# The down product's high part against both parts of Wo in one matmul of 512 columns

## What was changed

In all batches but the last, one matmul takes the high part of the product against Wo's high and low parts, 512 columns, into a whole bank of PSUM; the low part against Wo's high part adds to the first half. ScalarE copies the second half to SBUF, and VectorE adds the first half to it. The four chunks then need four banks of their own: the second shared chunk moves to `spare` and the second expert chunk to `front`, which the next batch's h product uses, with waits for that. The gate reads row 0 of the summed chunks. The last batch keeps three matmuls of 256 columns.

```diff
-            return down[0][:, c, :] if net == SHARED else (down[1], spare)[c][:, 0, :]
+            return ((down[0], spare), (down[1], front))[net][c]
...
-                    pool.wait_ge(row_done, 2 * b + i + 1)
-                    nc.gpsimd.partition_broadcast(gate_half(gate_in, net), gate_half(gate_row[0:1], net), P
+                    pool.wait_ge((shared_summed, expert_summed)[i][0], b + 1)
+                    nc.gpsimd.partition_broadcast(gate_half(gate_in, net), net_sum[0:1, net, 0, :], P
...
+            def copy_small(b, net, c):
+
+                act.wait_ge((down_shared_ready, down_ready)[net][c], b + 1)
+                if c > 0:
+                    act.wait_ge((shared_summed, expert_summed)[net][c - 1], b + 1)
+                else:
+                    wait(act, (shared_summed, expert_summed)[net][SC - 1], b)
+                nc.scalar.copy(net_small[:, net, :], down_bank(net, c)[:, 1, :]
+                               ).then_inc((shared_small, expert_small)[net][c], 1)
...
-                act.wait_ge(down_shared_ready, SC * b + 1)
-                nc.scalar.copy(gate_half(gate_row, SHARED), down_bank(SHARED, 0)[0:1, :]).then_inc(row_done, 1)
-                act.wait_ge(down_ready[0], b + 1)
-                nc.scalar.copy(gate_half(gate_row, EXPERT), down_bank(EXPERT, 0)[0:1, :]).then_inc(row_done, 1)
+                for net in (SHARED, EXPERT):
+                    if one_part(kind):
+                        act.wait_ge((down_shared_ready, down_ready)[net][0], b + 1)
+                        nc.scalar.copy(net_sum[0:1, net, 0, :], down_bank(net, 0)[0:1, 0, :]
+                                       ).then_inc((shared_summed, expert_summed)[net][0], 1)
+                    else:
+                        copy_small(b, net, 0)
                 if kind != "last":
                     hT_hi(b + 1)
-
                 wait(act, exp_warm_done, b)
                 nc.scalar.activation(act_warm[:, :], ones[:, :], ACT.Exp).then_inc(exp_warm_done, 1)
+                if not one_part(kind):
+                    copy_small(b, SHARED, 1)
                 act.wait_ge(shift_done, b + 1)
                 nc.scalar.activation(lexp[:, :], lshift[:, :], ACT.Exp, accum_out=lsum[:, :]).then_inc(exp_done, 1)
+                if not one_part(kind):
+                    copy_small(b, EXPERT, 1)
...
+            def sum_parts(b, net, c):
+
+                dve.wait_ge((shared_small, expert_small)[net][c], b + 1)
+                nc.vector.tensor_tensor(net_sum[:, net, c, :], down_bank(net, c)[:, 0, :], net_small[:, net, :], ALU.add
+                                        ).then_inc((shared_summed, expert_summed)[net][c], 1)
...
+                        sum_parts(b, net, 0)
...
+                    sum_parts(b, SHARED, 1)
                 dve.wait_ge(exp_done, b + 1)
...
-                    dve.wait_ge(down_shared_ready, SC * (b + 1))
-                    nc.vector.scalar_tensor_tensor(out=part[:, c, :], in0=down_bank(SHARED, c), scalar=wgt[:, 1:2],
+                    if one_part(kind):
+                        dve.wait_ge(down_shared_ready[c], b + 1)
+                        shared = down_bank(SHARED, c)[:, 0, :]
+                    else:
+                        dve.wait_ge(shared_summed[c], b + 1)
+                        shared = net_sum[:, SHARED, c, :]
+                    nc.vector.scalar_tensor_tensor(out=part[:, c, :], in0=shared, scalar=wgt[:, 1:2],
                                                    in1=h_keep[:, c, :], op0=ALU.mult, op1=ALU.add
                                                    ).then_inc(part_done, 1)
                 for c in range(SC):
+                    if one_part(kind):
+                        dve.wait_ge(down_ready[c], b + 1)
+                        expert = down_bank(EXPERT, c)[:, 0, :]
+                    else:
+                        if c > 0:
+                            sum_parts(b, EXPERT, c)
+                        dve.wait_ge(expert_summed[c], b + 1)
+                        expert = net_sum[:, EXPERT, c, :]
                     dve.wait_ge(part_done, SC * b + c + 1)
-                    dve.wait_ge(down_ready[c], b + 1)
                     wait(dve, out_stored[c], 16 * b)
-                    nc.vector.scalar_tensor_tensor(out=out_sb[:, c, :], in0=down_bank(EXPERT, c), scalar=wgt[:, 0:1],
+                    nc.vector.scalar_tensor_tensor(out=out_sb[:, c, :], in0=expert, scalar=wgt[:, 0:1],
                                                    in1=part[:, c, :], op0=ALU.mult, op1=ALU.add
...
+                wait(pe, final_done[1], b - 1)
                 for c in range(SC):
                     last = product_rows(front[:, c, :], c)
...
-                terms = [(f, l, r) for f in range(FC) for l, r in PASSES]
-                for i, (f, l, r) in enumerate(terms):
-                    if kind == "first" and c == 0 and i % (len(terms) // 2) == 0:
+                bank = down_bank(net, c)
+                for f in range(FC):
+                    if kind == "first" and c == 0 and f % FPH == 0:
                         pe.wait_ge(piece_split[WO[f // FPH]], 2 if net == EXPERT else 1)
-                    last = nc.tensor.matmul(down_bank(net, c), prod_split[:, net, l, f, c * P:(c + 1) * P],
-                                            wo_split[:, net, r, f, :], start=i == 0, stop=i == len(terms) - 1)
+                    hi, lo = (prod_split[:, net, l, f, c * P:(c + 1) * P] for l in (HI, LO))
+                    if one_part(kind):
+                        nc.tensor.matmul(bank[:, 0, :], hi, wo_split[:, net, HI, f, :], start=f == 0, stop=False)
+                        nc.tensor.matmul(bank[:, 0, :], hi, wo_split[:, net, LO, f, :], start=False, stop=False)
+                    else:
+                        nc.tensor.matmul(bank[:, :, :], hi, wo_split[:, net, :, f, :], start=f == 0, stop=False)
+                    last = nc.tensor.matmul(bank[:, 0, :], lo, wo_split[:, net, HI, f, :], start=False,
+                                            stop=f == FC - 1)
                 return last
...
-                down_chunk(kind, 0, SHARED).then_inc(down_shared_ready, 1)
+                down_chunk(kind, 0, SHARED).then_inc(down_shared_ready[0], 1)
                 pe.wait_ge(prod_lo_done, TILES * (b + 1))
                 if kind != "first":
                     for k in WO:
                         pe.wait_ge(piece_split[k], b + 2)
                 down_chunk(kind, 0, EXPERT).then_inc(down_ready[0], 1)
                 wait(pe, final_done[1], b)
-                pe.wait_ge(row_done, 2 * b + 1)
-                down_chunk(kind, 1, SHARED).then_inc(down_shared_ready, 1)
+                if kind == "first":
+                    pe.wait_ge(tT_lo_done, 2)
+                down_chunk(kind, 1, SHARED).then_inc(down_shared_ready[1], 1)
+                if kind != "last":
+                    pe.wait_ge(h_done, b + 1)
                 down_chunk(kind, 1, EXPERT).then_inc(down_ready[1], 1)
```

More of the change, by code:

```diff
@@ L92, in conditioned_residual_kernel @@
         g0T_sb = sb("g0T_sb", [P, DC, 2 * D])
-        gate_row = sb("gate_row", [1, 2 * D])
         gate_in = sb("gate_in", [P, 2 * D])
@@ L107, in conditioned_residual_kernel @@
         wgt = sb("wgt", [P, 2])
-        part = sb("part", [P, SC, D])
+        net_sum = sb("net_sum", [P, 2, SC, D])
+        net_small = sb("net_small", [P, 2, D])
+        part = net_sum[:, SHARED]
         out_sb = sb("out_sb", [P, SC, D])
@@ L147, in conditioned_residual_kernel @@
         prod_hi_done, prod_lo_done = sem("prod_hi_done"), sem("prod_lo_done")
+        down_shared_ready = [sem(f"down_shared{c}_ready") for c in range(SC)]
         down_ready = [sem(f"down{c}_ready") for c in range(SC)]
+        shared_small = [sem(f"shared{c}_small") for c in range(SC)]
+        expert_small = [sem(f"expert{c}_small") for c in range(SC)]
+        shared_summed = [sem(f"shared{c}_summed") for c in range(SC)]
+        expert_summed = [sem(f"expert{c}_summed") for c in range(SC)]
         g0T_ready, g0T_done = sem("g0T_ready"), sem("g0T_done")
@@ L154, in conditioned_residual_kernel @@
             ("hT_lo_done", hT_lo_done))}
-        down_shared_ready, z_added = sem("down_shared_ready"), sem("z_added")
-        row_done, gate_in_ready = sem("row_done"), sem("gate_in_ready")
+        z_added = sem("z_added")
+        gate_in_ready = sem("gate_in_ready")
         z_done, z_relu_done, l_part_done = sem("z_done"), sem("z_relu_done"), sem("l_part_done")
@@ L239, in gate_half, with one_part @@
             return ap[:, D:] if net == SHARED else ap[:, :D]
+        def one_part(kind):
+            return kind == "last"
         def over_batches(eng, body):
```

## The computation

```python
# x (8, 256, 256), T (100, 256, 256), F = 1024
h = x + einsum('bij,bjk->bik', T[steps - 1], x)

def ffn(h, wi0, wi1, wo):
    return gelu(h @ wi0) * (h @ wi1) @ wo

share_out = ffn(h, sWi0, sWi1, sWo)
expert_out = ffn(h, Wi0[label], Wi1[label], Wo[label])   # per batch
gate_in = concatenate([expert_out[:, 0], share_out[:, 0]], -1)
w = softmax(relu(gate_in @ g0) @ g1, -1)
out = h + expert_out * w[:, 0] + share_out * w[:, 1]
```

## Baseline

| What | Value |
|---|---|
| time, median of 3 runs (lowest to highest) | 303.02 us (302.92 to 303.25) |
| the profiled execution: its own time, its span | 303.76 us, 301.9 us |
| TensorE busy, granted clock | 297.4 us (99%), 1.0 of 2.4 GHz |
| VectorE busy, ScalarE busy | 212.0 us (70%), 172.2 us (57%) |
| up products, 1,536 matmuls of 256 columns | 102.8 + 102.6 us |
| down product, 576 + 192 matmuls of 256 columns | 70.7 + 24.3 us |
| chain that ended last, by engine | TensorE 91%, DMA 3%, VectorE 2%, ScalarE 2% |

### Profiler output for the unedited kernel

How to read it: one execution, slowest core, us unless ns; L and a number is a source line. 1 busy time by engine, 2 the same in 40 slices (tenths; PEclk the granted TensorE clock), 3 DMA queues, 4 the chain that set the end, 5 groups by cost and what they waited for, 6 DMA issues and landing times.

```text
span 301.9 us, 6632 instructions
## 1 busy us (share of the span) xinstructions
PE 297.4 (99%) x2452; PEld 296.5 (98%) x2452; DVE 212.0 (70%) x398; ACT 172.2 (57%) x278; POOL 15.8 (5%) x30
## 2 busy tenths in 40 slices
PE   8999999999999999999999999999999999999996
PEld 8999999999999999999999999999999999999996
DVE  2599866886469855788476964688746985578635
ACT  4597735862377624774259743586336772476431
POOL 0000021000200001000010001100020000200010
PEclk9999999999999999999999999999999999999999
DMA  5999159751644325461534605254163441210001
GB/s 160 316 361 299 59 140 242 243 182 37 148 126 158 124 72 137 124 190 68 146 78 158 197 20 156 78 191 156 35 153 115 150 138 51 88 37 0 2 1 35
DMA packets 46879, 39.02 MB, mean 129 GB/s; under 512 B 15252, under 2 KB 38164, under 8 KB 46868
## 3 DMA queue, kind: packets, MB, share of 16 engines
q1 hardware_dynamic: 46452, 38.55, 42.6%
q10 hardware_dynamic: 416, 0.33, 0.4%
HBM read 34.93 MB, written 3.93 MB: 129 GB/s over the span
## 4 chain that ended last, share of the span: by engine, by line
PE 91%; DMA 3%; DVE 2%; ACT 2%; SPq 1%; issue 1%; DVEq 0%
PE up_gate L694 29%; PE up_lin L694 29%; PE down L704 22%; PE spare L704 8%; PE front L665 3%; DMA raw<-in_L_cond_sWi_dram 3%; DVE wo_split L553 1%; SPq L251 1%; DVE wi_split L553 0%; DMA steps_sb<-in_itok_B_dram 0%; ACT prod_split L442 0%; ACT wi_split L437 0%; SPq L273 0%; ACT g0T_sb L467 0%; ACT wo_split L437 0%
## 5 line engine op out<-in xcount | busy, mean ns | idle before, releaser
L694 PE MATMUL up_gate<-hT_split,wi_split 128*128 128x256 f32 x768 | 102.8, 283 | 0.4 <-DVE wi_split L553 0.4
L694 PE MATMUL up_lin<-hT_split,wi_split 128*128 128x256 f32 x768 | 102.6, 283 | 0.0
L694 PEld LDWEIGHTS up_gate<-hT_split,wi_split 128*128 128x128 f32 x768 | 96.7, 192 | 0.6 <-issue 0.6
L694 PEld LDWEIGHTS up_lin<-hT_split,wi_split 128*128 128x128 f32 x768 | 96.8, 192 | 0.0
L704 PE MATMUL down<-wo_split,prod_split 128*128 128x256 f32 x576 | 70.7, 283 | 0.2 <-DVE prod_split L560 0.2
L704 PEld LDWEIGHTS down<-wo_split,prod_split 128*128 128x128 f32 x576 | 69.7, 192 | 0.4 <-DVE prod_split L560 0.4
L573 DVE TENSOR_TENSOR prod<-up_lin,prod 128x512 f32<-128x512 f32 x64 | 44.1, 689 | 36.7 <-PE up_lin L694 28.1
L452 ACT ACTIVATE prod<-up_gate 128x512 f32<-128x512 f32 x64 | 38.3, 598 | 51.7 <-PE up_gate L694 45.2
L442 ACT CAST prod_split<-prod 128x512 fp32r<-128x512 f32 x64 | 39.3, 614 | 9.4 <-DVE prod L573 9.4
L560 DVE TENSOR_TENSOR prod_split<-prod,prod_split 128x512 fp32r<-128x512 f32 x64 | 43.7, 682 | 0.7
L553 DVE TENSOR_TENSOR wi_split<-raw,wi_split 128x1024 fp32r<-128x1024 f32 x34 | 41.3, 1214 | 2.4 <-ACT wi_split L437 2.3
(11 more groups left out here) (68 smaller groups left out, 134.3 us busy)
## 6 DMA issues: line engine op xcount, KB each, us to landing
raw<-in_L_cond_Wi_dram SPq DMA_DIRECT2D x32, 512.0 KB, 3.9
raw<-in_L_cond_Wo_dram SPq DMA_DIRECT2D x16, 512.0 KB, 4.2
out_dram<-out_sb SPq DMA_DIRECT2D x16, 128.0 KB, 1.8
x_sb<-in_x_dram SPq DMA_DIRECT2D x7, 256.0 KB, 2.8
h_spill<-h_blocks SPq DMA_DIRECT2D x28, 64.0 KB, 1.8
hT_blocks<-h_spill SPq DMA_DIRECT2D x7, 256.0 KB, 2.8
T_blocks<-in_L_cond_T_dram SPq DMA_DIRECT2D x48, 32.0 KB, 2.3
raw<-in_L_cond_sWi_dram SPq DMA_DIRECT2D x4, 256.0 KB, 3.7
```

The lines of the kernel that those rows point to most:

```text
L694: last = nc.tensor.matmul(bank[:, j, :], wi_split[m][:, net, l, c, f * P:(f + 1) * P], hT_split[:, r, c, :], start=i == 0, stop=i == len(t ...
```

## A guess before measuring

TensorE, busy 99% of the span, was taken to bound the kernel; 224 x 13.3 ns = 3.0 us saved on its path, with no new stall expected, gave 300.1 us, range 298.6 to 302.3 us.

## Measured

About level: a run takes 0.39% less time than it did.

The changed kernel takes 302.31 us (median of 7 runs, 301.72 to 302.59), the kernel before 303.26 us beside it (302.92 to 303.93). The ratio is 0.9961, with a 95% interval of 0.9947 to 0.9975: 0.95 us faster, where 2.9 us had been forecast. Measured again on another occasion it took 302.12 us against 303.38 us, a ratio of 0.9958 (0.9943 to 0.9974).

A forecast was written before the change was run, and what follows sets the result against it.

The forecast's parts named there:

- one instruction goes, 13.3 ns less: Down products of seven batches: each three matmuls become two, 360 ns become 347 ns; 224 x 13.3 ns = 3.0 us saved.
- That split: Down product's 256-column matmul: 288 cycles, assumed one cycle per column plus 32 cycles (13.3 ns) per instruction.
- The copies and adds hold TensorE up nowhere: Per batch, four copies of some 0.4 us and four adds of some 0.45 us on ScalarE and VectorE; no new stall.
- the low half of the turned h: Gate's chain: one add makes it about 0.5 us later than 118.19 us; over a microsecond is left.
- the first product of the next batch: Ended at 124.74 us; TensorE needs it only when its third tile starts, 5.76 us after 120.42 us.
- the first weight split: Start of the next batch: later adds push it by about 1 us, without a new stall.
- 512 columns take twice 120 ns: Down product: nothing saved, later adds stall TensorE a little at each boundary; 303.8 us; no separate chance given.
- a long matmul hides all but a few ns: Down product's 512-column matmul: the gain would be nearer 4.5 us; no separate chance given.

## Afterwards

### Why the prediction was wrong in size and right in direction

**The main cause.** The change replaces three matmuls of 256 columns, 360 ns, by one of 512 and one of 256. On TensorE such a pair takes 353.4 ns, not the 346.7 ns that the two sizes add up to when each stands among its like (226.7 and 120.0 ns). So a pair saves 6.6 ns where 13.3 ns had been forecast. In 224 pairs that is 1.5 us, and by the starts in the trace TensorE's work is in fact 1.44 us shorter (1.29 us in the six middle batches, 0.15 us in the first), not 3.0 us.

**The step that failed** is the term "one instruction goes, 13.3 ns less": the forecast gave each matmul a cycle a column and 13.3 ns beside it, and counted one 13.3 ns less for each pair. That split was called an assumption, and it is right for matmuls of one size: with stretches of 256, 384 and 512 columns put behind the kernel's last batch, where the other engines are idle, a matmul took 120.0, 174 and 227 ns. What was wrong is that the two sizes, put next to each other, would keep these paces. Pairs of 512 and 256 in such a quiet stretch took 353 ns as well, with the same weights, in two banks, in one piece or two. Three rivals are so put aside: the traffic of other engines, the operand in two pieces, and the bank that both write. The order shows the cause in the kernel itself: with the eight long matmuls of a chunk first and the eight short ones behind, and nothing else changed, a chunk took 2.79 us in place of 2.83 us and the kernel 301.43 us, 1.9 us under the kernel before. What in TensorE makes a long matmul of FP32R lose beside a short one was not found.

The Trainium skill, page "TensorE: Matmul & The Clock Gate", section "Back-to-back issue gap", gives a cycle a column and about 2.5 ns as the gap of a warm matmul taken by itself. With bf16 operands the trace agrees (2.6 ns); with this kernel's FP32R operands it does not (13.3 ns), and there the measurement decides.

**A second, smaller term was missing.** The time of an execution is longer than its profiled span, by 2.14 us in the changed kernel and by 1.82 us in the kernel before, 0.32 us more that the profile's rows do not hold. 1.44 - 0.32 = 1.12 us, and 0.95 and 1.26 us were measured. With the change's semaphores drawn together in fewer counters the 0.3 us were gone (1.83 us, in the reordered kernel); what they are was not settled, since sixteen unused semaphores and eight that one engine used once added nothing.

**The copies and adds hold TensorE up nowhere, as forecast.** With the long matmul taken apart into two of 256 columns, and all copies, adds, banks and waits left in, TensorE waited for the same three things as in the kernel before, under 2 us in all and all in the first batch, and a middle batch took 36.00 us as before. That kernel still took 303.94 us against 303.38 us: 0.36 us of the difference lie outside the span, as above, and the rest is within what spans vary by. In the changed kernel the low half of the turned h came 1.64 us ahead of the product that needs it and the first product of the next batch 1.45 us, and the first weight split moved by 0.95 us, where about 1 us had been said.

**The other ways the forecast named** did not come about. In one of them 512 columns take twice 120 ns, nothing is saved, and the later adds stall TensorE. Among its like the long matmul takes 227 ns; beside a short one the next start comes 232 to 241 ns later, near twice 120, but then the short one takes 113 to 120 ns, and the later adds added no stall. In the other a long matmul hides all but a few ns of its cost beside the columns; it keeps the 13.3 ns.

**The last batch's exception is right.** The change leaves three matmuls of 256 columns in the last batch. With the last batch done as the others (in the reordered kernel with fewer counters), the copy and the add stand behind the last matmul, and the kernel took 0.7 us longer.

### What to carry to other kernels

Merging two matmuls with the same weights into one longer one saves at most what an instruction costs beside its columns, here 13.3 ns with FP32R; with bf16 that cost was 2.6 ns, so there would be far less to save. Read the pace of each size from starts in a stretch of that size, and then the pace of the mixture, since the two can differ. Put matmuls of one size next to each other, where the work allows it: alternating lost half of the forecast gain (1.44 of 3.0 us were left), and the reorder brought some 0.7 us back. While one engine is busy all the time, adds and copies on the others cost no time in the span here, as long as that engine does not have to wait for them and they do not stand behind its last instruction.

### What was not expected of the hardware

- FP32R matmuls of 512 columns lose 6.7 ns in a pair with 256 and 12.7 ns with 384, while 480 or 448 with 256 take what a cycle a column and 13.3 ns each add up to, and bf16 512 with 256 loses nothing either.
- In stretches of one size FP32R takes 13.3 ns a matmul over a cycle a column (256, 384 and 512 columns), bf16 2.6 ns (256 and 512).
- FP32R matmuls of 128 columns in a stretch of their own start some 112 ns apart, against 120.0 ns for 256; a pair of 512 and 128 takes 338.5 ns.
- Time less span rose by 0.32 us with the change and fell back by 0.31 us when its counters were drawn together; sixteen unused semaphores moved it by nothing.
